# A gated attention and feed-forward block: the second product wholly in high and low parts, in another order

### What is the reference?

```python
# 16 batches x 128 rows x 256, all float32
x = x + tanh(g_xattn) * mix(layernorm(x), k, bias, ctx, ctx)      # per head: causal convolution of v*x2 with k, plus skip, times x1
xf = layernorm(x).reshape(2048, 256)
g = (xf @ gate_w.T) * gate_s            # gate_w, up_w: (704, 256), ternary
u = (xf @ up_w.T) * up_s
hdn = silu(g) * u
out = (hdn @ down_w.T) * down_s         # down_w: (256, 704), ternary
x = x + tanh(g_ffn) * out
```

### What does the change do?

For pairs 1 to 7 all six units of the second product are split; for pair 0 all six are plain. Units 0 to 3 of both tiles come first, then unit 4 of both, and unit 5 stays in the next stage. The weights' parts are made in three steps of two units, in stages 4 and 5 (high) and 4, 5 and 6 (low). VectorE takes the third mask of an even stage behind h of units 4 and 5. The second normalization (`center2`, `normalize2`), the transposes, `sum_skip` and `skip_product` move within the stages.

```diff
 def units(pair, done):
     return pair // 2 * NU + done
+
+
+def has_split_down(pair):
+
+    return pair is not None and pair > 0
+
+
+def parts(pair, done):
+
+    return (pair // 2 - 1) * NU + done
 def landed(h):
...
-        h_hi = sb("h_hi", [P, SPLIT, TOK], F32R)
-        h_lo = sb("h_lo", [P, SPLIT, TOK], F32R)
+        h_hi = sb("h_hi", [P, NU, TOK], F32R)
+        h_lo = sb("h_lo", [P, NU, TOK], F32R)
...
-        wd_hi = sb("wd_hi", [P, SPLIT, L], F32R)
-        wd_lo = sb("wd_lo", [P, SPLIT, L], F32R)
+        wd_hi = sb("wd_hi", [P, NU, L], F32R)
+        wd_lo = sb("wd_lo", [P, NU, L], F32R)
...
                                         ).then_inc(quarter_masked, 1)
             def h_low(pair, u):
-                pool.wait_ge(h_hi_ready, pair // 2 * SPLIT + u + 1)
+                pool.wait_ge(h_hi_ready, parts(pair, u + 1))
                 nc.gpsimd.tensor_tensor(h_lo[:, u, :], h_all[:, u, :], h_hi[:, u, :].bitcast(F32), ALU.subtract
                                         ).then_inc(h_lo_ready, 1)
...
+            inverse_std2(0)
-            inverse_std2(0)
+            add_skip(2)
+            mask_quarter(2, 2)
-            mask_quarter(2, 2)
-            add_skip(2)
+            scale_down(0)
+            scale_down(1)
-            h_low(0, 0)
+            scale_down(2)
-            h_low(0, 1)
+            scale_down(3)
-            scale_down(0)
-            scale_down(1)
+            scale_down(4)
...
             for k in range(EARLY + 1, LAST + 1):
                 a, b = first_half(k), second_half(k)
                 mask_quarter(k, 0)
                 if k == 4:
-                    scale_down(2)
-                    scale_down(3)
+                    scale_down(5)
+                if has_split_down(b):
+                    h_low(b, 2)
                 if b is not None:
-                    h_low(b, 2)
                     skip_terms(k + 1)
                 else:
                     c_low(upcoming(k))
                 mask_quarter(k, 1)
+                if has_split_down(b):
+                    h_low(b, 3)
                 if b is not None:
-                    h_low(b, 3)
-                    inverse_std1(upcoming(k))
-                    if k == 4:
-                        scale_down(4)
                     c_low(upcoming(k))
                 else:
                     skip_terms(k + 1)
                 mask_quarter(k, 2)
+                if has_split_down(b):
+                    h_low(b, 4)
                 if a is not None:
                     h_low(a, 0)
-                if b is None:
-                    inverse_std1(upcoming(k))
+                inverse_std1(upcoming(k))
                 if a is not None:
                     h_low(a, 1)
+                if has_split_down(b):
+                    h_low(b, 5)
                 v_low(upcoming(k))
                 inverse_std2(k - 1)
                 add_skip(k)
-                if k == 4:
-                    scale_down(5)
         @block.scalar
         def _(act):
...
                 nc.scalar.activation(stk[:, s, :, :].rearrange("p b l -> p (b l)").rearrange("p (r n) -> p r n", n=P),
                                      ident[:, :].unsqueeze(1).broadcast_to([P, BQ * L // P, P]), ACT.Copy, scale=0.0
                                      ).then_inc(stk_zeroed[s], 1)
+
+            def down_high(n):
+                act.wait_ge(wd_scaled, 2 * (n + 1))
+                nc.scalar.activation(wd_hi[:, 2 * n:2 * n + 2, :], wd[:, 2 * n:2 * n + 2, :], ACT.Copy
+                                     ).then_inc(wd_hi_ready, 1)
             def h_high(pair, u):
                 act.wait_ge(h_ready, units(pair, u + 1))
...
+            xT_high(0)
+            gate_up_high(3)
-            xT_high(0)
-            gate_up_high(3)
+            act.wait_ge(wd_loaded, 3 * 16)
+            act.wait_ge(tanh_ready, 1)
+            nc.scalar.activation(wd_s[:, :], wd_s[:, :], ACT.Copy, scale=tanh_g[:, 1:2]).then_inc(wd_s_ready, 1)
+            take_quarter(3, 1)
-            take_quarter(3, 1)
-            act.wait_ge(wd_loaded, 3 * 16)
-            act.wait_ge(tanh_ready, 1)
-            nc.scalar.activation(wd_s[:, :], wd_s[:, :], ACT.Copy, scale=tanh_g[:, 1:2]).then_inc(wd_s_ready, 1)
-            h_high(0, 0)
-            h_high(0, 1)
-            center2(2)
-            normalize2(2)
-            times_bias(5)
...
             for k in range(EARLY + 1, LAST + 1):
                 a, b = first_half(k), second_half(k)
                 if b is not None:
                     silu(b, 3)
-                take_quarter(k, 0)
-                if b is not None:
-                    h_high(b, 2)
+                    take_quarter(k, 0)
+                    if has_split_down(b):
+                        h_high(b, 2)
+                    center2(k - 2)
+                    normalize2(k - 2)
+                    if has_split_down(b):
+                        h_high(b, 3)
+                    take_quarter(k, 1)
+                    times_bias(upcoming(k - 1))
+                    spread_cT(k)
                     xT_high(k - 2)
-                    h_high(b, 3)
-                else:
-                    c_high(upcoming(k))
-                spread_cT(k)
-                take_quarter(k, 1)
-                if k == 4:
-                    act.wait_ge(wd_scaled, SPLIT)
-                    nc.scalar.activation(wd_hi[:, :, :], wd[:, 0:SPLIT, :], ACT.Copy).then_inc(wd_hi_ready, 1)
-                if b is not None:
                     c_high(upcoming(k))
                     silu(b, 4)
+                    take_quarter(k, 2)
+                    if has_split_down(b):
+                        h_high(b, 4)
+                    silu(b, 5)
                     center1(upcoming(k))
-                    take_quarter(k, 2)
-                    silu(b, 5)
+                    if has_split_down(b):
+                        h_high(b, 5)
+                    if k == 4:
+                        down_high(0)
                     normalize1(upcoming(k))
                     v_high(upcoming(k))
+                    center2(k - 1)
+                    normalize2(k - 1)
+                    times_bias(upcoming(k))
                 else:
+                    take_quarter(k, 0)
+                    c_high(upcoming(k))
+                    spread_cT(k)
                     xT_high(k - 2)
+                    take_quarter(k, 1)
+                    if k == 5:
+                        down_high(1)
+                        down_high(2)
                     take_quarter(k, 2)
                     if a is not None:
                         silu(a, 0)
                         h_high(a, 0)
+                        silu(a, 1)
                     center1(upcoming(k))
                     if a is not None:
-                        silu(a, 1)
+                        h_high(a, 1)
+                        silu(a, 2)
                     normalize1(upcoming(k))
-                    if a is not None:
-                        h_high(a, 1)
                     v_high(upcoming(k))
-                center2(k - 1)
-                if a is not None:
-                    silu(a, 2)
-                normalize2(k - 1)
-                times_bias(upcoming(k))
         @block.vector
         def _(dve):
...
                     dve.wait_ge(res_free[s], 16 * (pair // 2))
                 nc.vector.tensor_tensor(res[:, s, :], unit_ps[:, s, 0:L], x1[:, (pair + s) % XSLOTS, :], ALU.add
                                         ).then_inc(res_ready, 1)
+
+            def down_low(n):
+                dve.wait_ge(wd_hi_ready, n + 1)
+                nc.vector.tensor_tensor(wd_lo[:, 2 * n:2 * n + 2, :], wd[:, 2 * n:2 * n + 2, :],
+                                        wd_hi[:, 2 * n:2 * n + 2, :].bitcast(F32), ALU.subtract).then_inc(wd_lo_ready, 1)
             def gate_up_low(n):
                 dve.wait_ge(wgu_hi_ready, n + 1)
...
             statistics2(0)
             mask_most(2, 1)
             residual1(1)
+            skip_product(2)
+            mask_most(2, 2)
             statistics2(1)
-            mask_most(2, 2)
+
+            mask_most(3, 0)
             xT_low(0)
-            skip_product(2)
-
-            mask_most(3, 0)
             statistics1(4)
             xT_low(1)
             mask_most(3, 1)
...
                 a, b, r = first_half(k), second_half(k), remainder(k)
                 if b is not None:
                     times_up(b, 2)
-                mask_most(k, 0)
-                if b is not None:
+                    mask_most(k, 0)
                     times_up(b, 3)
-                if r is not None:
-                    residual2(r, 0)
-                    residual2(r, 1)
-                if k == 4:
-                    gate_up_low(4)
-                mask_most(k, 1)
-                if b is not None:
+                    if k == 4:
+                        gate_up_low(4)
+                    mask_most(k, 1)
+                    residual1(k - 1)
+                    skip_product(k)
```

(87 more changed lines are left out.)

### What did one profiled run look like?

The page is one execution under the profiler, slowest core; times in us unless marked ns, Lnnn a source line. Parts: engine busy times, 40 slices in busy tenths (PEclk is TensorE's granted clock), DMA queues, the critical chain, the costliest instruction groups (busy, mean ns, idle before and its releaser), DMA issues.

```text
span 239.1 us, 6318 instructions
## 1 busy us (share of the span) xinstructions
PE 206.2 (86%) x2418; PEld 163.3 (68%) x2418; DVE 167.8 (70%) x305; ACT 127.5 (53%) x280; POOL 155.8 (65%) x192
## 2 busy tenths in 40 slices
PE   7557677986499999998999899999999999999894
PEld 7433443865386869686868687786868696878783
DVE  6877796996828688667868777868686877643331
ACT  3656655856634575548553766266745734443340
POOL 7777786689966579656965697757865755350130
PEclk9855997999979999999999999999999999999999
DMA  5789574334153042514153244402321201000101
GB/s 151 267 283 297 190 250 161 101 122 156 44 172 117 3 154 92 191 53 153 65 163 109 66 134 151 141 22 77 103 69 45 69 0 47 1 3 0 47 0 44
DMA packets 22213, 25.77 MB, mean 108 GB/s; under 512 B 2664, under 2 KB 18088, under 8 KB 22056
## 3 DMA queue, kind: packets, MB, share of 16 engines
q1 hardware_dynamic: 21616, 24.85, 31.7%
q10 hardware_dynamic: 568, 0.53, 0.7%
HBM read 10.69 MB, written 2.10 MB: 53 GB/s over the span
## 4 chain that ended last, share of the span: by engine, by line
PE 57%; POOL 14%; ACT 10%; DVE 9%; issue 8%; ACTq 0%; POOLq 0%; DVEq 0%
PE out_ps L963 15%; PE unit_ps L919 10%; PE unit_ps L921 8%; PE unit_ps L920 8%; PE unit_ps L1029 6%; PE g_ps L940 6%; POOL A L379 4%; POOL h_lo L385 3%; PE out_ps L986 3%; ACT gate L574 3%; DVE A L763 2%; ACT Gs L539 2%; POOL rstd L332 2%; POOL rstd L339 2%; ACT h_hi L590 2%
## 5 line engine op out<-in xcount | busy, mean ns | idle before, releaser
L763 DVE TENSOR_TENSOR A<-g_ps,ins 128x1536 f32<-128x1536 f32 x48 | 84.2, 1754 | 20.0 <-PE g_ps L940 19.8
L379 POOL TENSOR_TENSOR A<-Gs,ins 128x512 f32<-128x512 f32 x48 | 63.7, 1327 | 35.9 <-ACT Gs L539 35.9
L919 PE MATMUL unit_ps<-xT_hi,wgu_hi 128*128 128x256 f32 x176 | 52.9, 301 | 6.8 <-DVE xT_lo L797 3.0
L963 PE MATMUL out_ps<-A,cT_wide 128*32 128x128 f32 (+1 forms) x1024 | 51.2, 342 | 0.5 <-DVE skip L778 0.5
L920 PE MATMUL unit_ps<-xT_lo,wgu_hi 128*128 128x256 f32 x176 | 49.4, 281 | 0.0
L921 PE MATMUL unit_ps<-xT_hi,wgu_lo 128*128 128x256 f32 x176 | 49.4, 281 | 0.0
L804 DVE SCALAR_TENSOR_TENSOR h<-unit_ps,scal,gate 128x256 f32<-128x256 f32 (+1 forms) x48 | 23.2, 483 | 26.1 <-ACT gate L574 25.9
L940 PE MATMUL g_ps<-c_stk,v_stk 32*128 32x128 f32 (+1 forms) x512 | 28.4, 318 | 14.2 <-DVE A L763 8.9
L385 POOL TENSOR_TENSOR h_lo<-h,h_hi 128x256 fp32r<-128x256 f32 x32 | 23.5, 736 | 25.6 <-ACT h_hi L590 25.6
L919 PEld LDWEIGHTS unit_ps<-xT_hi,wgu_hi 128*128 128x128 f32 x176 | 33.1, 188 | 10.1 <-DVE xT_lo L797 4.0
L963 PEld LDWEIGHTS out_ps<-A,cT_wide 128*32 128x32 f32 x1024 | 28.9, 113 | 15.8 <-issue 5.5
(11 more groups left out here) (70 smaller groups left out, 299.4 us busy)
## 6 DMA issues: line engine op xcount, KB each, us to landing
ins<-packed SPq DMA_DIRECT2D x29, 256.0 KB, 3.2
c_stk<-c_sp SPq DMA_DIRECT2D x48, 128.0 KB, 2.1
v_stk<-v_sp SPq DMA_DIRECT2D x48, 128.0 KB, 2.1
out<-res SPq DMA_DIRECT2D x16, 128.0 KB, 2.1
wgu<-gate_up SPq DMA_DIRECT2D x1, 1408.0 KB, 7.2
wd<-down SPq DMA_DIRECT2D x1, 640.0 KB, 4.8
ins<-packed ACTq DMA_DIRECT2D x2, 256.0 KB, 4.7
ins<-packed SPq DMA_DIRECT2D x2, 128.0 KB, 2.6
```

The lines of the kernel that those rows point to most:

```text
L379: nc.gpsimd.tensor_tensor(by_batch(A[:, a_slot(h, w), RG - 1, :], w), by_batch(Gs[:, w, :], w), T(h, w).unsqueeze(1).broadcast_to([P, n, B ...
L763: nc.vector.tensor_tensor(by_batch(A[:, a_slot(h, w), 0:RG - 1, :].rearrange("p r n -> p (r n)"), w), by_batch(g_ps[:, 0:RG - 1, :].rearra ...
L919: nc.tensor.matmul(dest, w_hi, a_hi, start=first, stop=False)
L963: last = nc.tensor.matmul(out_ps[rg * QUAD:(rg + 1) * QUAD, mb * P:L], w_at, A[:, a_slot(h, w), rg, n * width:(n + 1) * width], start=((mb ...
```

### How long did it take before?

| | |
|---|---|
| time, median of three | 239.87 us (239.03 to 244.23) |
| the profiled execution | 240.9 us, span 239.1 us |
| TensorE busy | 206.2 us (86%) |
| VectorE busy | 167.8 us (70%) |
| GpSimd busy | 155.8 us (65%) |
| ScalarE busy | 127.5 us (53%) |
| chain that ended last, TensorE | 57% of the span |

### Faster or slower?

Run time went down by 6.8%.

The changed kernel takes 223.04 us (median of 4 runs, 222.58 to 223.99). The kernel before took 239.03, 239.87, 244.23 and 244.53 us in the same comparison. Some executions of a kernel fall into a slower state, over 1.5% above its fastest, as the last two of these did, and the ratios leave them out. The ratio is 0.932, 95% interval 0.9261 to 0.9379: 16.4 us less than the mean of the first two. The profiled executions have spans of 239.1 us before and 221.0 us after, so 18.1 us are to be found between these two.

What follows compares the result with a forecast made beforehand. TensorE was taken to set the pace, 206.2 of 239.1 us busy. The sum was 239.9 - 2.8 (arithmetic) - 4.5 (first pair) - 4.9 (steady waits) + 2.0 (new waits) = 229.7 us, range 225.0 to 236.5.

Steps and rivals of the forecast that it cites:

- Units 4 and 5 in split form: Tile pairs 1 to 7: three passes at 0.36 us replace a plain product of 0.43 or 0.53 us, -3.4 us.
- The first pair: Pair 0's second product: the 3.4 us wait for GpSimd's scaled weights and the slow passes behind it go, -3.4 and -1.1 us.
- The steady waits: TensorE's 9.8 us of waits for h, Gs and xT_lo: reordering wins an estimated half, -4.9 us.
- New waits: Each pair adds two high and two low parts behind silu, and the third mask starts later: estimated +2 us.
- The way to the other side: Third mask behind both h too late for next scores: 1.75 us exposed in eight pairs, 246.6 us; slower by over 2%: 0.06.

Runs made afterwards that it cites:

- the kernel with the plain pair 0 and the swap: Kernel before with pair 0's second product plain and, on GpSimd in stage 4, the fifth weight scaling ahead of tile 6's inverse deviation: 239.05 us, ratio 0.9952.

### Why was the prediction right in its direction and too small?

Forecast were 229.7 us with a range of 225.0 to 236.5, and faster by over 2% with a chance of 0.76. The direction was right; the measured 223.04 us lies 2 us under the range. The gain was forecast at 10 us and measured at 16.4 to 16.8 us against runs of before of 239.5 and 239.9 us; between the two profiles it is 18.1 us.

**The main cause.** The kernel became faster because what TensorE waits for now comes earlier in the queues of the other engines: TensorE's idle time fell by 13.0 us of the 18.1. It is not one move. Put back alone in the kernel after, each part costs, by the time and by the profile from tile 4 on: the third mask ahead of the last h 9.0 and 10.1 us (232.05 us), the first four units' weights' parts in the middle of stage 4 5.8 and 4.2 us (228.81), the second normalization ahead of the next Gs 5.1 and 3.9 us (228.16), plain units 4 and 5 2.3 and 2.0 us (225.34). By the profiles they add to 20.2 us, more than the 17.0 that the whole change gains there; so they are not gains of their own: the third mask, by the trace, did little harm in the kernel before and here keeps the other moves from costing. Built up in the kernel before, parts of it brought next to nothing: ratio 0.9994 with a plain first pair, 0.9952 with an earlier scaling besides, 0.9963 with the normalization moved too.

**Units 4 and 5 in split form: forecast -3.4 us, measured -2.0 to -2.3.** The mechanism was right: a plain product takes longer than the three passes that replace it. The size was off because the 0.53 us of a plain product behind the scores was compared with 0.36 us for three steady passes; the first split pass there takes 0.32 us itself, so two products go from 1.06 to 0.91 and not to 0.72 us. The Trainium skill, "FP8 and Floating Point Precision", section "TensorE Precision Notes", says that true float32 takes four passes through the array; four passes at the measured 0.12 us would be an estimate of 0.48 us, and the plain product took 0.43.

**The first pair: forecast -4.5 us, and the step failed in its mechanism.** TensorE waited 3.4 us there for GpSimd's scaling of the weights. It was said that the wait and the half clock behind it would go since GpSimd loses four low parts of h there, scales the weights earlier, and no split weights are needed for this pair. They went: stage 4 fell from 18.85 to 11.98 us. But GpSimd's low parts were not what held it, and the split weights, named only in passing, did most. With the first pair made plain alone in the kernel before, the wait was still 3.1 us and the time 0.9994 of before, and with the scaling moved ahead too that wait went, but stage 4 still took 16.35 us. The instruction that stood ahead of the scaling on GpSimd also needed a variance from VectorE, and VectorE was making the weights' low parts. What freed stage 4 was above all that these parts are made later: put back alone they made it 16.17 us, 4.2 of the 6.9 us. The prediction read what lay ahead of the scaling on its own engine, as the chain of waits showed it; it did not ask when the other input would have been ready, which was 0.9 us before it was used. The stage won more than 4.5 us since a wait of 1.2 us for the normalized tile (xn), which the sum left out, went as well, and one of 0.9 us for Gs.

**The steady waits: half of 9.8 us forecast, -4.9; measured 9.8 to 2.0 us, -7.8.** These are the waits for h, for the low part of the transposed input and for Gs (ScalarE's copy of a quarter of the scores). All three rows went or shrank, 6.9 us of it from tile 5 on. Gs stood behind the second normalization: put back, 3.3 us of waiting return, six times. The other two, h of unit 1 and the transposed input, did not come back with the normalization, the mask or the weights' parts put back, and stayed as they were when the normalization was moved in the kernel before. So they hang on other moves, which no run took apart. That half of the waits would go was an estimate with nothing measured behind it.

**New waits: forecast +2 us, none came.** Ten more high and low parts net, with more of the weights' parts, keep ScalarE and GpSimd busy for 6.8 and 7.6 us more, and no wait of TensorE names either of them behind the start.

**The way to the other side** was a third mask that ends too late for the next scores, 246.6 us. It is the reverse: scores wait for masks 6 times for 9.1 us, all in the first tiles, as before. It is the mask in its old place that would have cost 9.0 us.

The sum from the spans: stage 4 6.9 us, waits from tile 5 on 6.9, arithmetic there 2.1, and 1.15 up to tile 4 that is no gain that can be told, together 17.0 of 18.1 us. The last 1.1 us are busy time of TensorE: from tile 5 on it fell by 3.3 us (156.3 to 153.0), of which the arithmetic explains 2.1. They were not traced to a cause. The forecast was too small mainly by 2.9 us of steady waits, the 2.0 us of new waits and the 1.2 us for xn.

### What carries over to other kernels?

An instruction that releases a wait has several conditions, and the chain of waits shows only the last. Before one is removed, ask when the next would have been met: here it was met only 0.9 us sooner, on another engine, and relieving the engine named gave 0.3 us. Preparation for later work belongs behind the last thing that the bound engine waits for in this stage, on every queue that it touches. Moves in several queues can be worth 7% together while three of them, put one on another, bring under 0.5%; a part that brings nothing alone is not thereby useless.

### What did the runs show of the hardware?

A wait of TensorE can cost more than its length. With the third mask put back, behind a wait of 2.0 us the passes went from 0.12 to 0.21 us, not at once but 1.5 us later, and at 92.0 us back: the granted clock was 0.98 from 87.0 to 88.5 us, 0.52 from there to 92.0 and 1.00 behind that, so it fell from the level of 2.4 GHz to that of 1.2 and rose again. With the weights' parts put back, behind a wait of 2.2 us 20 records took 6.27 us for 4.32. It need not be so. Behind three waits of 1.2 us in the first of these kernels the passes stayed at 0.12. Behind waits of 1.2 and 0.9 us in stage 4 the kernel before made its 40 mixing products in 1.51 us, where behind 0.9 and 0.9 us in the same place the kernel with the plain pair 0 and the swap took 2.79. The Trainium skill, "TensorE: Matmul & The Clock Gate", section "What's actually happening", names these two rates and says that how busy the array has been sets which; the drops told here all came behind waits. Its section "Wait — 56ns, not 53.3ns?" gives a matmul's spacing as its columns over the clock, with a fixed 2.5 ns when warm; for 256 columns that is an estimate of 0.109 and 0.213 us. The passes here take 0.12 and 0.21.

The first full-width product behind the scores, which use 32 rows at a time, is dearer than the next ones. In the chain of the kernel after its first pass takes 0.31 or 0.32 us, in 16 cases from 50 us on, where the next take 0.12; behind the transposes, which are full-width themselves, it takes 0.12. The number format makes no difference: two plain products cost 1.06 us behind the scores and 0.86 elsewhere, 0.20 more as well.
